# Two expert layers on one core: x's first half on ScalarE's queue, expert numbers on GpSimd's queue, and W1's second k of steps 2 and 3 in one transfer

## The chip, the cores and the metric

The kernel runs on one core of a Trainium2 chip. The metric is device time in microseconds; lower is better. The profiler's span, from the first to the last instruction, is a little shorter than the device time of the same execution.

## The reference

x has the shape (2, 1024, 256), all in float32. Each of the two batches has an expert number (0 to 7). Cut to what matters:

```
h   = gelu(x @ W1 + b1)                              # 256 -> 1024, the same W1 for both batches
y   = concat(h @ W2 + b2, h @ We[idx] + be[idx])     # 1024 -> 192, and 1024 -> 64 by the batch's expert
x   = x + y
out = x + (x @ L1[idx].T + l1b[idx])                 # 256 -> 256 by the batch's expert
```

## The kernel before

The 2048 tokens are four tiles t of 512 (NT = 4). x lies transposed, so the 256 inputs are two blocks k of 128 partitions, and the 1024 hidden values are eight blocks j. A step s = 8t + j makes one block of h: product A (x times W1, over both k) into one of four PSUM banks `a_ps`, then gelu, then product B four steps behind it into `y_ps`, and once per tile product C into `z_ps`.

Every product is done with split operands. A float32 operand w is rounded to `w_hi`, and `w_lo` is w - `w_hi`; a product is three matmuls, hi by hi, hi by lo and lo by hi. So every operand that arrives by DMA passes a rounding and a subtraction before TensorE has all of it. ScalarE (ACT) rounds most of them (`split_x_hi`, `split_w1_hi`), VectorE (DVE) rounds two pieces of W1 and some of x (`round_w1`) and does all subtractions (`split_x_lo`, `split_w1_lo`).

The order on every engine is written out by hand, with semaphores between the engines. What matters here is the start:

- W1 comes in six pieces, `W1_PIECES`, each (k0, k1, j0, j1): piece 0 is k = 0 of steps 0 and 1, piece 1 is k = 0 of steps 2 and 3, piece 2 is k = 1 of steps 0 and 1, piece 3 is k = 1 of steps 2 and 3, and pieces 4 and 5 are both k of steps 4 and 5, and 6 and 7. Pieces 0 to 3 have 128 KB each. Each has its own transfer on SyncE's (SP's) queue and its own semaphore `w1_in[n]`.
- x of tile 0, k = 0 comes in two halves of 256 tokens (128 KB each), and k = 1 in one transfer of 256 KB.
- SP issues, in order: W1 piece 0, x's first half, x's second half, W1 piece 1, x's k = 1, W1 pieces 2, 3 and 4, W2's first piece; then it waits for the expert numbers (`idx_in`) and reads the first of them, to load that expert's weights.
- The expert numbers (8 bytes) are issued by ACT, b1 (4 KB) by GpSimd (POOL). POOL then makes an identity matrix, which is wanted much later.
- TensorE (PE) does no real work until W1 piece 0 and x's first half are there and rounded. Until then `warm_up` gives it matmuls over zeros: twelve of 128 columns (L552), two of 512 (L554), and one of 512 into each of two `a_ps` banks (L556), which also clears these for what follows.
- `first_steps` then does k = 0 of steps 0 and 1 in half-width matmuls (L566, twelve in all, 256 columns each), k = 0 of steps 2 and 3, and k = 1 of steps 0 to 3 (L591 hi by hi, L594 lo of x, L596 lo of W1; 512 columns). From step 4 on, L612, L615 and L618 are product A, L633 to L635 product B, and L657 to L662 product C.
- DVE's order at the start is: round W1 piece 0 (L401), round x's first half (L465), its lo (L467), lo of W1 piece 0 (L396), lo of x's second half (L471), lo of W1 piece 1 (L396), round half of x's k = 1 (L475), lo of it (L391), lo of W1 pieces 2 and 3 (L396). ACT's is: round x's second half (L333), W1 piece 1 (L298), the other half of x's k = 1 (L337), W1 pieces 2 and 3 (L298), then the first gelu (L316).

Of the kernel before, what the change touches and what calls it, by code (L numbers as in the profile page):

```python
# [27 lines left out]
P = 128  # L28
# [6 lines left out]
HALF = TOK // 2  # L35
# [3 lines left out]

W1_PIECES = [(0, 1, 0, 2), (0, 1, 2, FIRST), (1, 2, 0, 2), (1, 2, 2, FIRST), (0, 2, FIRST, 6), (0, 2, 6, 8)]  # L40
W1_BY_DVE = (0, 4)
V_PIECES = [(0, 2), (2, 4), (4, 8)]
WE_FIRST = 4


def loads(NT, KI, SH):

    x = [("x", n, hi - lo) for n, (_, _, lo, hi) in enumerate(x_pieces(NT, KI))]
    w1 = [("w1", n, (k1 - k0) * (j1 - j0) * P) for n, (k0, k1, j0, j1) in enumerate(W1_PIECES)]
    w2 = [("w2", n, (hi - lo) * SH) for n, (lo, hi) in enumerate(V_PIECES)]  # L50
    return [w1[0], x[0], x[1], w1[1], x[2]] + w1[2:5] + [w2[0], w1[5]] + w2[1:] + x[3:]


def x_pieces(NT, KI):
    return [(0, 0, 0, HALF), (0, 0, HALF, TOK)] + [(t, k, 0, TOK) for t in range(NT) for k in range(KI) if t + k > 0]
# [10 lines left out]
def two_layer_kernel(nc, xw, idx, b1, expert_w, expert_b, out):  # L66


    _, NJ = b1.shape
    B = idx.shape[1]  # L70
    E, _, KI2 = expert_b.shape
# [13 lines left out]
    def piece(name, n):  # L85
        first = 0
        for piece_name, m, length in loads(NT, KI, SH):
            if (piece_name, m) == (name, n):
                return stretch(xw, first, length)
            first += length  # L90
# [3 lines left out]

    def w1_piece_of(k, j):
        return next(n for n, (k0, k1, j0, j1) in enumerate(W1_PIECES) if k0 <= k < k1 and j0 <= j < j1)

    def w1_hi_count(n):
        return sum((m in W1_BY_DVE) == (n in W1_BY_DVE) for m in range(n + 1))

    with ExitStack() as ctx:
# [3 lines left out]
        def sem(name):  # L105
            return ctx.enter_context(nc.semaphore(name))

        x_raw = sb("x_raw", [P, NT, KI, TOK])
        x_hi = sb("x_hi", [P, NT, KI, TOK], F32R)
        x_lo = sb("x_lo", [P, NT, KI, TOK], F32R)  # L110
        w1_raw = sb("w1_raw", [P, KI, NJ, P])
# [19 lines left out]
        idx_sb = sb("idx_sb", [1, B], I32)  # L131
# [4 lines left out]
        z_ps = [ctx.enter_context(nc.psum_tensor(f"z_ps{n}", [P, TOK], F32)) for n in range(OC)]  # L136
# [15 lines left out]
        def out_count(t, c, n):  # L152

            return OC * t + n * OC + c + 1

        idx_in = sem("idx_in")
        b1_in = sem("b1_in")
        w1_in = [sem(f"w1_in{n}") for n in range(len(W1_PIECES))]
        x_in = [[sem(f"x_in{t}_{k}") for k in range(KI)] for t in range(NT)]
        x_first_in = sem("x_first_in")  # L160
        w2_in = [sem(f"w2_in{n}") for n in range(len(V_PIECES))]
        we_in = [sem(f"we_in{b}") for b in range(B)]
# [33 lines left out]
        def w1_part(w, n):  # L196
            k0, k1, j0, j1 = W1_PIECES[n]
            return w[:, k0:k1, j0:j1]
# [7 lines left out]
        @block.sync  # L206
        def _(sp):
            def load_w1(n):
                k0, k1, j0, j1 = W1_PIECES[n]
                part = piece("w1", n)  # L210
                sp.dma_start(w1_part(w1_raw, n), part.rearrange("p (k j c) -> p k j c", k=k1 - k0, j=j1 - j0))\
                    .then_inc(w1_in[n], 16)

            def load_w2(n):
                lo, hi = V_PIECES[n]
                sp.dma_start(w2_raw[:, lo:hi].rearrange("p j c -> p (j c)"),
                             piece("w2", n)).then_inc(w2_in[n], 16)

            def load_x(t, k):
                sp.dma_start(x_raw[:, t, k], piece("x", 1 + t * KI + k)).then_inc(x_in[t][k], 16)  # L220


            load_w1(0)
            sp.dma_start(x_raw[:, 0, 0, 0:HALF], piece("x", 0)).then_inc(x_first_in, 16)
            sp.dma_start(x_raw[:, 0, 0, HALF:TOK], piece("x", 1)).then_inc(x_in[0][0], 16)
            load_w1(1)
            load_x(0, 1)
            load_w1(2)
            load_w1(3)
            load_w1(4)  # L230
            load_w2(0)

            sp.wait_ge(idx_in, 16)

            def load_expert_first(b):

                e = bass.ds(sp.value_load(idx_sb[0:1, b:b + 1], min_val=0, max_val=E - 1), 1)
                sp.dma_start(ex_raw[:, b, 0:WE_FIRST * PART],
                             expert_w[e, 0:P * WE_FIRST * PART].rearrange("e (p n) -> p (e n)", p=P)).then_inc(we_in[b], 16)
                return e  # L240

            def load_expert_rest(b, e):
                sp.dma_start(ex_raw[:, b, WE_FIRST * PART:],
                             expert_w[e, P * WE_FIRST * PART:].rearrange("e (p n) -> p (e n)", p=P)).then_inc(ex_in[b], 16)
                sp.dma_start(eb_col[:, b], expert_b[e].rearrange("e p n -> p (e n)")).then_inc(eb_in[b], 16)

            first_expert = load_expert_first(0)
            load_w1(5)
            load_w2(1)
            load_w2(2)  # L250
            load_expert_rest(0, first_expert)
            for t in range(1, NT):
                for k in range(KI):
                    load_x(t, k)
                if t < B:
                    load_expert_rest(t, load_expert_first(t))
            for t in range(NT):
                for n, cols in enumerate(columns(t, NT)):
                    if t < NT - 1:
                        for c in range(OC):  # L260
                            sp.wait_ge(o_ready, out_count(t, c, n))
                            sp.dma_start(out_part(t, c, n), o_sb[:, t % 2, c, cols]).then_inc(stored[t % 2], 16)
                    else:

                        c = OC - 1
                        sp.wait_ge(o_ready, OC * t + n + 1)
                        sp.dma_start(out_part(t, c, n), o_sb[:, t % 2, c, cols]).then_inc(stored[t % 2], 16)
            for n in range(2):
                sp.wait_ge(stored[n], 16 * OC * sum(len(columns(t, NT)) for t in range(n, NT, 2)))

        def w2_of(n):
            lo, hi = V_PIECES[n]
            return w2_raw[:, lo:hi]

        def we_of(b, n):
            lo, hi = V_PIECES[n]
            return ex_raw[:, b, 0:NJ * PART].rearrange("p (j c) -> p j c", j=NJ)[:, lo:hi]
# [3 lines left out]

        @block.gpsimd
        def _(pool):
            pool.dma_start(b1_col[:], b1).then_inc(b1_in, 16)
            nc.gpsimd.memset(ident[:], 0.0).then_inc(ident_zero, 1)
            pool.wait_ge(ident_zero, 1)
            nc.gpsimd.affine_select(ident[:], ident[:], pattern=[[-1, P]], base=0, channel_multiplier=1,
                                    compare_op=ALU.not_equal, fill=1.0).then_inc(ident_ready, 1)

        @block.scalar  # L290
        def _(act):
# [2 lines left out]
                nc.scalar.activation(x_hi[:, t, k], x_raw[:, t, k], ACT.Copy).then_inc(x_hi_ready[t][k], 1)  # L294

            def split_w1_hi(n):
                act.wait_ge(w1_in[n], 16)
                nc.scalar.activation(w1_part(w1_hi, n), w1_part(w1_raw, n), ACT.Copy).then_inc(w1_hi_ready, 1)  # L298

            def split_v_hi(b, n):  # L300
                lo, hi = V_PIECES[n]
                act.wait_ge(w2_in[n], 16)
# [23 lines left out]
                                         ACT.Copy).then_inc(x1_hi_ready, 1)  # L326


            act.dma_start(idx_sb[:], idx).then_inc(idx_in, 16)
            act.wait_ge(warm_set, 1)  # L330
            nc.scalar.activation(warm_act[:], warm_act[:], ACT.Gelu)
            act.wait_ge(x_in[0][0], 16)
# [55 lines left out]
        def _(dve):  # L388
# [5 lines left out]
            def split_w1_lo(n):  # L394
                dve.wait_ge(w1_hi_by_dve if n in W1_BY_DVE else w1_hi_ready, w1_hi_count(n))
                nc.vector.tensor_tensor(w1_part(w1_lo, n), w1_part(w1_raw, n), w1_part(w1_hi, n).bitcast(F32),  # L396
                                        ALU.subtract).then_inc(w1_lo_ready, 1)

            def round_w1(n):
                dve.wait_ge(w1_in[n], 16)  # L400
                nc.vector.tensor_copy(w1_part(w1_hi, n), w1_part(w1_raw, n)).then_inc(w1_hi_by_dve, 1)  # L401

            def split_v_lo(b, n):
# [142 lines left out]
        def _(pe):  # L546
            def warm_up():


                zeros = nc.const_aps.tensor(0.0, [P, 1], F32).bitcast(mybir.dt.bfloat16)[:, 0:1].to_broadcast([P, TOK])  # L550
                for _ in range(WARM):
                    nc.tensor.matmul(z_ps[0][:, 0:P], zeros[:, 0:P], zeros[:, 0:P], start=True, stop=True)  # L552
                for _ in range(2):
                    nc.tensor.matmul(z_ps[0][:], zeros[:, 0:P], zeros, start=True, stop=True)  # L554
                for j in range(2):
                    nc.tensor.matmul(a_ps[j][:], zeros[:, 0:P], zeros, start=True, stop=False)  # L556

            def wait_w1_hi(n):
                pe.wait_ge(w1_hi_by_dve if n in W1_BY_DVE else w1_hi_ready, w1_hi_count(n))

# [206 lines left out]
```

## Time and profile before

| | |
|---|---|
| median of 3 runs | 107.29 us (107.23 to 107.8) |
| the profiled execution | 107.21 us |
| its span | 105.4 us |
| PE busy | 101.9 us, 97% of the span |
| PE weight loads | 84.4 us, 80% |
| ACT busy | 59.0 us, 56% |
| DVE busy | 54.8 us, 52% |
| DMA | 7.17 MB, mean 68 GB/s |

A device time is 1.8 us longer than the span of the same execution. Shares are averages over the whole span; the first 8 us, where all loads come in, look different from the rest.

### The profile page before, as it was taken

What the parts mean: (1) busy time and instruction counts of PE and PEld (TensorE: products, weight loads), DVE (VectorE), ACT (ScalarE), POOL (GpSimd) and SP (SyncE); (2) the same over time, 40 slices, a digit from 0 to 9 for tenths busy, and PEclk for the clock granted to TensorE, in tenths of its full rate; (3) what the DMA queues carried; (4) which work ended last, traced back from release to release, by engine and by line L of the source; (5) the groups of instructions that cost most, each with busy time, mean ns of one, the idle gap of its engine ahead of it and who ended that gap; (6) DMA issues with size and microseconds to landing.
All of it is one profiled execution on the core that took longest, in us unless ns stands there. A gap on an engine that the chain in (4) does not pass through costs nothing.

```text
span 105.4 us, 1322 instructions
## 1 busy us (share of the span) xinstructions
PE 101.9 (97%) x478; PEld 84.4 (80%) x478; DVE 54.8 (52%) x99; ACT 59.0 (56%) x104; POOL 1.4 (1%) x7
## 2 busy tenths in 40 slices
PE   6999999999999999999999999999999999999990
PEld 5578888888888888888888888888888888888980
DVE  0768788754499670272229560254226820227941
ACT  5349998996689643444449470444448540440450
POOL 5000000000000000000000000000000000000000
PEclk9999999999999999999999999999999999999999
DMA  2989899000000000005000000004000000004114
GB/s 77 261 233 306 260 385 375 2 0 0 0 0 3 3 0 0 6 0 199 0 0 0 0 0 0 0 6 166 33 0 0 0 0 0 0 0 163 42 51 148
DMA packets 5192, 7.17 MB, mean 68 GB/s; under 512 B 834, under 2 KB 3138, under 8 KB 5186
## 3 DMA queue, kind: packets, MB, share of 16 engines
q1 hardware_dynamic: 4864, 6.82, 19.6%
q10 hardware_dynamic: 290, 0.26, 0.7%
q8 instruction: 4, 0.07, 0.3%
q0 software_dynamic: 32, 0.00, 0.1%
q14 instruction: 2, 0.02, 0.0%
HBM read 4.99 MB, written 2.10 MB: 67 GB/s over the span
## 4 chain that ended last, share of the span: by engine, by line
PE 97%; DVE 0%; issue 0%
PE y_ps L634 13%; PE y_ps L635 13%; PE y_ps L633 13%; PE a_ps L618 12%; PE a_ps L615 12%; PE a_ps L612 12%; PE z_ps L662 3%; PE z_ps L658 3%; PE z_ps L657 3%; PE a_ps L566 2%; PE a_ps L596 1%; PE z_ps L552 1%; PE a_ps L594 1%; PE a_ps L591 1%; PE z_ps L554 1%; PE a_ps L556 1%
## 5 line engine op out<-in xcount | busy, mean ns | idle before, releaser
L428 DVE TENSOR_TENSOR h_lo<-h_full,h_hi 128x512 fp32r<-128x512 f32 x32 | 22.1, 690 | 38.4 <-ACT h_full L317 38.2
L316 ACT ACTIVATE h_hi<-a_ps,b_col 128x512 fp32r<-128x512 f32 x32 | 22.1, 689 | 32.6 <-PE a_ps L618 31.9
L634 PE MATMUL y_ps<-h_hi,v_hi 128*128 128x512 f32 x60 | 23.4, 389 | 0.0
L633 PE MATMUL y_ps<-h_hi,v_lo 128*128 128x512 f32 x60 | 23.4, 389 | 0.0
L635 PE MATMUL y_ps<-h_lo,v_hi 128*128 128x512 f32 x60 | 23.3, 389 | 0.0
L317 ACT ACTIVATE h_full<-a_ps,b_col 128x512 f32<-128x512 f32 x32 | 21.9, 685 | 0.0
L618 PE MATMUL a_ps<-x_hi,w_lo 128*128 128x512 f32 x56 | 21.8, 389 | 0.0
L612 PE MATMUL a_ps<-x_hi,w_hi 128*128 128x512 f32 x56 | 21.8, 389 | 0.0
L615 PE MATMUL a_ps<-x_lo,w_hi 128*128 128x512 f32 x56 | 21.8, 389 | 0.0
L633 PEld LDWEIGHTS y_ps<-h_hi,v_lo 128*128 128x128 f32 x60 | 11.3, 188 | 2.4
L634 PEld LDWEIGHTS y_ps<-h_hi,v_hi 128*128 128x128 f32 x60 | 11.3, 188 | 2.3
L635 PEld LDWEIGHTS y_ps<-h_lo,v_hi 128*128 128x128 f32 x60 | 11.3, 188 | 2.3
L615 PEld LDWEIGHTS a_ps<-x_lo,w_hi 128*128 128x128 f32 x56 | 10.5, 188 | 2.2
L612 PEld LDWEIGHTS a_ps<-x_hi,w_hi 128*128 128x128 f32 x56 | 10.5, 188 | 2.2
L618 PEld LDWEIGHTS a_ps<-x_hi,w_lo 128*128 128x128 f32 x56 | 10.5, 188 | 2.1
L325 ACT ACTIVATE x_hi<-x_full 128x512 fp32r<-128x512 f32 (+1 forms) x10 | 5.5, 548 | 5.8 <-DVE x_full L441 3.9
L441 DVE SCALAR_TENSOR_TENSOR x_full<-y_ps,eb_col,x_raw 128x512 f32<-128x512 f32 (+1 forms) x8 | 5.2, 683 | 3.7 <-PE y_ps L635 3.6
L458 DVE TENSOR_SCALAR o_sb<-z_ps,eb_col 128x512 f32<-128x512 f32 (+1 forms) x7 | 4.7, 707 | 0.1
L447 DVE TENSOR_TENSOR x_lo<-x_full,x_hi 128x512 fp32r<-128x512 f32 (+1 forms) x8 | 4.7, 619 | 0.1
L657 PE MATMUL z_ps<-x_hi,l_lo 128*128 128x512 f32 x12 | 4.7, 389 | 0.0
L658 PE MATMUL z_ps<-x_hi,l_hi 128*128 128x512 f32 x12 | 4.7, 389 | 0.0
L391 DVE TENSOR_TENSOR x_lo<-x_raw,x_hi 128x512 fp32r<-128x512 f32 x7 | 4.6, 685 | 0.2 <-ACT x_hi L337 0.2
(81 smaller groups left out, 87.0 us busy)
## 6 DMA issues: line engine op xcount, KB each, us to landing
x_raw<-xw SPq DMA_DIRECT2D x7, 256.0 KB, 4.9
out<-o_sb SPq DMA_DIRECT2D x6, 256.0 KB, 2.1
ex_raw<-expert_w SPq DMA_DIRECT2D x2, 384.0 KB, 4.9
w_raw<-xw SPq DMA_DIRECT2D x4, 128.0 KB, 2.7
w_raw<-xw SPq DMA_DIRECT2D x2, 256.0 KB, 4.2
w_raw<-xw SPq DMA_DIRECT2D x2, 192.0 KB, 4.1
w_raw<-xw SPq DMA_DIRECT2D x1, 384.0 KB, 4.3
x_raw<-xw SPq DMA_DIRECT2D x2, 128.0 KB, 2.2
```

The source lines that it names most:

```text
L316: nc.scalar.activation(h_hi[:, s % H_SLOTS], a_ps[s % A_BANKS][:], ACT.Gelu, bias=b1_col[:, j:j + 1])
L317: nc.scalar.activation(h_full[:, s % H_SLOTS], a_ps[s % A_BANKS][:], ACT.Gelu, bias=b1_col[:, j:j + 1]).then_inc(gelu_done, 1)
L325: nc.scalar.activation(x1_hi[:, t % 2, c, cols], x1_full[:, t % 2, c, cols], ACT.Copy).then_inc(x1_hi_ready, 1)
L428: nc.vector.tensor_tensor(h_lo[:, n], h_full[:, n], h_hi[:, n].bitcast(F32), ALU.subtract).then_inc(h_ready, 1)
L612: nc.tensor.matmul(bank[:], w1_hi[:, k, j], x_hi[:, t, k], start=(k == 0), stop=False)
L615: nc.tensor.matmul(bank[:], w1_hi[:, k, j], x_lo[:, t, k], start=False, stop=False)
L618: last = nc.tensor.matmul(bank[:], w1_lo[:, k, j], x_hi[:, t, k], start=False, stop=(k == KI - 1))
L633: nc.tensor.matmul(y_ps[c][:], v_lo[:, b, j, out_cols], h_hi[:, n], start=(j == 0), stop=False)
L634: nc.tensor.matmul(y_ps[c][:], v_hi[:, b, j, out_cols], h_hi[:, n], start=False, stop=False)
L635: last = nc.tensor.matmul(y_ps[c][:], v_hi[:, b, j, out_cols], h_lo[:, n], start=False, stop=(j == NJ - 1))
L657: nc.tensor.matmul(z_ps[c][:], l1_lo[:, b, k, out_cols], hi, start=(k == 0), stop=False)
L658: nc.tensor.matmul(z_ps[c][:], l1_hi[:, b, k, out_cols], hi, start=False, stop=False)
```

## The change

- x's first half is no longer the second transfer on SP's queue. ACT issues it, as its first instruction, where it issued the expert numbers before.
- The expert numbers go by POOL's queue, ahead of b1.
- Transfers of W1 have a table of their own, `W1_LOADS`. Pieces 2 and 3 come in one transfer of 256 KB with one semaphore (and as one block in the packed input, so a partition's row in it is 2 KB long instead of 1 KB). The roundings and subtractions stay in pieces as before.
- One of the two warm-up matmuls of 512 columns (L554) is gone.

```diff
+W1_LOADS = [(0, 0), (1, 1), (2, 3), (4, 4), (5, 5)]
...
+def w1_loads():
+    return [W1_PIECES[a][:3] + W1_PIECES[b][3:] for a, b in W1_LOADS]
...
+    def w1_load_of(n):
+        return next(m for m, (a, b) in enumerate(W1_LOADS) if a <= n <= b)
...
             load_w1(0)
-            sp.dma_start(x_raw[:, 0, 0, 0:HALF], piece("x", 0)).then_inc(x_first_in, 16)
             sp.dma_start(x_raw[:, 0, 0, HALF:TOK], piece("x", 1)).then_inc(x_in[0][0], 16)
             load_w1(1)
             load_x(0, 1)
             load_w1(2)
             load_w1(3)
-            load_w1(4)
             load_w2(0)
...
         def _(pool):
+            pool.dma_start(idx_sb[:], idx).then_inc(idx_in, 16)
             pool.dma_start(b1_col[:], b1).then_inc(b1_in, 16)
...
             def split_w1_hi(n):
-                act.wait_ge(w1_in[n], 16)
+                act.wait_ge(w1_in[w1_load_of(n)], 16)
...
-            act.dma_start(idx_sb[:], idx).then_inc(idx_in, 16)
+            act.dma_start(x_raw[:, 0, 0, 0:HALF], piece("x", 0)).then_inc(x_first_in, 16)
             act.wait_ge(warm_set, 1)
...
-                for _ in range(2):
-                    nc.tensor.matmul(z_ps[0][:], zeros[:, 0:P], zeros, start=True, stop=True)
+                nc.tensor.matmul(z_ps[0][:], zeros[:, 0:P], zeros, start=True, stop=True)
```

SP's first transfers before. `w_raw` is W1 or W2 as loaded, `x_raw` is x as loaded, sizes are partitions x elements:

```order
L211 DMA w_raw<-xw 128x256
L224 DMA x_raw<-xw 128x256
L225 DMA x_raw<-xw 128x256
L211 DMA w_raw<-xw 128x256
L220 DMA x_raw<-xw 128x512
L211 DMA w_raw<-xw 128x256 x2
L211 DMA w_raw<-xw 128x2x256
L216 DMA w_raw<-xw 128x384
L237 TENSOR_LOAD idx_sb
```

SP's first transfers in the changed kernel, the same place of the program:

```order
L221 DMA w_raw<-xw 128x256
L235 DMA x_raw<-xw 128x256
L221 DMA w_raw<-xw 128x256
L230 DMA x_raw<-xw 128x512
L221 DMA w_raw<-xw 128x512
L221 DMA w_raw<-xw 128x2x256
L226 DMA w_raw<-xw 128x384
L246 TENSOR_LOAD idx_sb
```

One transfer has left the front of this queue, and two of 128x256 have become one of 128x512, so everything behind the first stands one place earlier and what is behind W1 piece 3 two places.

POOL's queue in the changed kernel, from its first transfer on; before, the first of these rows was ACT's first and the rest stood as here:

```order
L293 DMA idx_sb<-idx 1x2x1
L294 DMA b_col<-b 128x8
L295 MEMSET ident 128x128
L297 ISA
L297 AFFINE_SELECT ident<-ident 128x128
```

POOL's other work moved behind one more transfer that it issues itself.

## Rows read from the trace of the kernel before

**Rows 1.** Page, the chain that ended last: shares of the span by engine.

```profile
PE 97%; DVE 0%; issue 0%
```

**Rows 2.** Timeline of PE: start us, duration us, engine, line, operation, count.

```profile
2.03 1.06 PE L554 MATMUL z_ps<-const-float32-0.0 128*128 128x512 bf16 x2
2.88 1.04 PE L556 MATMUL a_ps<-const-float32-0.0 128*128 128x512 bf16 x2
...
3.78 0.36 PE L566 MATMUL a_ps<-x_hi,w_hi 128*128 128x256 f32 x1
...
4.15 0.39 PE L566 MATMUL a_ps<-x_lo,w_hi 128*128 128x256 f32 x1
...
4.38 0.28 PE L566 MATMUL a_ps<-x_lo,w_hi 128*128 128x256 f32 x1
...
4.49 0.29 PE L566 MATMUL a_ps<-x_hi,w_hi 128*128 128x256 f32 x1
...
4.62 0.28 PE L566 MATMUL a_ps<-x_hi,w_hi 128*128 128x256 f32 x1
```

**Rows 3.** The chain in order of time, k = 1 of step 0: start us, us.

```profile
7.24 0.24 PE a_ps L594
7.48 0.33 PE a_ps L596
7.81 0.23 PE a_ps L591
```

**Rows 4.** Timeline of DVE; brackets: idle before it, and its releaser.

```profile
2.81 0.29 DVE L401 CAST w_hi<-w_raw 128x256 fp32r<-128x256 f32 x1 [1.92 <-DMA w_raw<-xw]
3.34 0.29 DVE L465 CAST x_hi<-x_raw 128x256 fp32r<-128x256 f32 x1 [0.24 <-DMA x_raw<-xw]
...
5.78 0.29 DVE L475 CAST x_hi<-x_raw 128x256 fp32r<-128x256 f32 x1 [0.43 <-DMA x_raw<-xw]
6.23 0.69 DVE L391 TENSOR_TENSOR x_lo<-x_raw,x_hi 128x512 fp32r<-128x512 f32 x1 [0.15 <-ACT x_hi L337]
6.83 0.95 DVE L396 TENSOR_TENSOR w_lo<-w_raw,w_hi 128x256 fp32r<-128x256 f32 x2
```

**Rows 5.** Timeline of ACT, the same columns.

```profile
6.13 0.42 ACT L298 ACTIVATE w_hi<-w_raw 128x256 fp32r<-128x256 f32 x1
6.91 0.42 ACT L298 ACTIVATE w_hi<-w_raw 128x256 fp32r<-128x256 f32 x1 [0.37 <-DMA w_raw<-xw]
7.91 0.69 ACT L316 ACTIVATE h_hi<-a_ps,b_col 128x512 fp32r<-128x512 f32 x1 [0.58 <-PE a_ps L596]
```

**Rows 6.** Timeline of the issues on SP's and ACT's queues.

```profile
0.75 0.39 SPq L211 DMA_DIRECT2D w_raw<-xw  x1
0.76 0.52 ACTq L329 DMA_DIRECT2D idx_sb<-idx  x1
1.20 0.42 SPq L224 DMA_DIRECT2D x_raw<-xw  x1
...
2.61 0.44 SPq L220 DMA_DIRECT2D x_raw<-xw  x1
...
3.10 1.59 SPq L211 DMA_DIRECT2D w_raw<-xw  x3
```

**Rows 7.** DMA issues at 1.1 to 1.3 us: queue, count, KB, us to landing.

```profile
w_raw<-xw SPq DMA_DIRECT2D x1, 128.0 KB, 2.0
x_raw<-xw SPq DMA_DIRECT2D x1, 128.0 KB, 2.1
...
b_col<-b POOLq DMA_DIRECT2D x1, 4.0 KB, 2.4
```

**Rows 8.** Windows: stretch us, busy by engine, PEclk, DMA share, GB/s.

```profile
1.70:3.80 2.10, 2.10 (x10) 0.82 (x8) 0.71 (x3) 1.09 (x2) 0.70 (x3) 1.00 0.85 231
...
4.40:5.60 1.20, 1.20 (x11) 1.20 (x11) 0.83 (x3) 0.42 (x1) 0.00 (x0) 1.00 1.06 335
```

**Rows 9.** Timeline of POOL.

```profile
1.24 0.66 POOL L284 DMA_DIRECT2D b_col<-b  x1 [0.78 <-POOLq L751]
...
2.36 0.28 POOL L287 TENSOR_SCALAR_AFFINE_SELECT ident<-ident 128x128 f32<-128x128 f32 x1 [0.24 <-POOL ident L285]
```

More of the change, by code:

```diff
@@ L48, in loads @@
     x = [("x", n, hi - lo) for n, (_, _, lo, hi) in enumerate(x_pieces(NT, KI))]
-    w1 = [("w1", n, (k1 - k0) * (j1 - j0) * P) for n, (k0, k1, j0, j1) in enumerate(W1_PIECES)]
+    w1 = [("w1", n, (k1 - k0) * (j1 - j0) * P) for n, (k0, k1, j0, j1) in enumerate(w1_loads())]
     w2 = [("w2", n, (hi - lo) * SH) for n, (lo, hi) in enumerate(V_PIECES)]
-    return [w1[0], x[0], x[1], w1[1], x[2]] + w1[2:5] + [w2[0], w1[5]] + w2[1:] + x[3:]
+    return [w1[0], x[0], x[1], w1[1], x[2]] + w1[2:4] + [w2[0], w1[4]] + w2[1:] + x[3:]
+def w1_loads():
+    return [W1_PIECES[a][:3] + W1_PIECES[b][3:] for a, b in W1_LOADS]
 def x_pieces(NT, KI):
@@ L157, in two_layer_kernel @@
         b1_in = sem("b1_in")
-        w1_in = [sem(f"w1_in{n}") for n in range(len(W1_PIECES))]
+        w1_in = [sem(f"w1_in{n}") for n in range(len(W1_LOADS))]
         x_in = [[sem(f"x_in{t}_{k}") for k in range(KI)] for t in range(NT)]
@@ L208, in load_w1 @@
             def load_w1(n):
-                k0, k1, j0, j1 = W1_PIECES[n]
+                k0, k1, j0, j1 = w1_loads()[n]
                 part = piece("w1", n)
-                sp.dma_start(w1_part(w1_raw, n), part.rearrange("p (k j c) -> p k j c", k=k1 - k0, j=j1 - j0))\
+                sp.dma_start(w1_raw[:, k0:k1, j0:j1], part.rearrange("p (k j c) -> p k j c", k=k1 - k0, j=j1 - j0))\
                     .then_inc(w1_in[n], 16)
@@ L247, in _ @@
             first_expert = load_expert_first(0)
-            load_w1(5)
+            load_w1(4)
             load_w2(1)
@@ L399, in round_w1 @@
             def round_w1(n):
-                dve.wait_ge(w1_in[n], 16)
+                dve.wait_ge(w1_in[w1_load_of(n)], 16)
                 nc.vector.tensor_copy(w1_part(w1_hi, n), w1_part(w1_raw, n)).then_inc(w1_hi_by_dve, 1)
@@ L738 @@
     parts = {"x": [xT[t, :, k, lo:hi] for t, k, lo, hi in x_pieces(NT, KI)],
-             "w1": [w1[:, k0:k1, j0:j1] for k0, k1, j0, j1 in W1_PIECES],
+             "w1": [w1[:, k0:k1, j0:j1] for k0, k1, j0, j1 in w1_loads()],
              "w2": [w2[:, lo:hi] for lo, hi in V_PIECES]}
```

## The prediction, made before the changed kernel ran

> **What bounds the kernel now.** I read the chain that ended last first. It lies on PE for 97% of the span, with nothing for DVE and nothing for issue [rows 1]. So a change pays only if it moves the whole stream of matmuls, and the whole edit sits in the first 8 us. I therefore read PE's timeline there. The reader is to see three things in it.
>
> First, the warm-up matmuls start 0.43 us apart ((2.88 - 2.03) / 2), which is the 1.2 GHz level for 512 columns, and the last of the four therefore frees PE at 2.88 + 2 x 0.43 = 3.74. The first real matmul starts at 3.78 [rows 2]. Its data are ready only just before: DVE's rounding of x's first half ends at 3.34 + 0.29 = 3.63 [rows 4], and 0.15 later PE begins. So two limits stand side by side there, and removing either alone gives at most the few hundredths between them.
>
> Second, the half-width matmuls at 4.15 and 4.38 are 0.23 apart, the ones at 4.49 and 4.62 only 0.13 [rows 2]. The granted clock stands at 1.00 in that whole stretch [rows 8], so the pitch is the row to go by: 256 columns at the 1.2 GHz level take 0.21, and PE went to the 2.4 GHz level at about 4.45.
>
> Third, in k = 1 of step 0 one piece of the chain, L596, takes 0.33 where its neighbours take 0.23 [rows 3]. It is the one that needs lo of W1 piece 2. DVE starts both subtractions of pieces 2 and 3 at 6.83 and ends them 0.95 later, so the first ends at about 6.83 + 0.42 = 7.25 (the 0.42 is that of the same size on ACT [rows 5]; two in 0.95 agrees). PE lost 0.10 there.
>
> **The change, term by term.**
>
> *The start.* SP issued W1 piece 0 at 0.75 and x's first half at 1.20; they landed 2.0 and 2.1 later, at 2.75 and 3.30 [rows 6, 7]. Now ACT issues x's half at 0.76, the moment at which it issued the expert numbers [rows 6]. If both transfers land as if alone, at 2.75 and 2.86, DVE rounds at 2.81 and 3.10 and is done at 3.39, and PE starts 0.15 later, at 3.54. With a bit of overlap between the two roundings it could be 3.50. That is the early bound, and PE is free then only because one warm-up matmul of 0.43 is gone: the remaining ones end at 3.31. The late bound: the 16 DMA engines were already 0.85 busy at 231 GB/s from 1.70 to 3.80 [rows 8], so at full share they move 231 / 0.85 = 272. Two transfers of 128 KB are 262 KB and take 0.96 us together. The landing of the second came 0.55 after the first with one queue, so the data began near 1.65, the pair is through at about 2.61, and lands 0.45 to 0.5 later, at 3.1. If they share evenly, W1 piece 0 lands 0.35 later than before, DVE rounds from 3.15 to 3.73, and PE starts at 3.88, which is 0.10 later than before.
>
> What is a start worth? Until 4.45 PE runs at the low level, where a half-width matmul takes 0.21; it is paid back later at 0.12 to 0.13 each. So an earlier start is worth 0.12 / 0.21 = 0.57 of itself: at the early bound (3.78 - 3.50) x 0.57 = 0.16, say 0.20 at most; at the late bound it costs 0.10. The middle is 3.69, worth 0.05. I count 0, because the next term overrides it.
>
> The Trainium skill, "DMA: Bandwidth & Descriptors", section "Issuing engines are not separate DMA queues", says that transfers from several issuing engines interleave on the same 16 engines, and that a second issuer saves only its sequencer's time. By that rule alone the start would be the late bound, 0.10 lost; the 0.85 share above points the same way without deciding it.
>
> *One transfer for W1 pieces 2 and 3.* This is the term on which I rest the sum. Before, ACT rounded piece 2 at 6.13, behind x's k = 1, without a wait, and piece 3 at 6.91 after waiting 0.37 for its data [rows 5]. So piece 3 landed at about 6.86, and piece 2 by 6.13. Now piece 2 is there only when both are. The chain after the landing is: 0.05 to ACT's start, 0.42 rounding, 0.04, 0.42 subtraction on DVE, all from the rows named. Before, its end was at 7.25. Bounds for the joint landing: the late one is that of piece 3 before, 6.86, as the bytes ahead of it are the same and the engines were full; then lo is ready at 6.86 + 0.93 = 7.79, and everything behind is 7.79 - 7.25 = 0.54 later. The early one: SP issued piece 2 at 3.10, and the issues were some 0.46 apart (1.20 after 0.75), so it goes out near 2.61 [rows 6], with the row length of 2 KB: the stretch with mostly such rows moved 335 GB/s [rows 8] where the one with 1 KB rows moved 231, which saves 262 / 272 - 262 / 335 = 0.18 at most. That gives 6.86 - 0.46 - 0.18 = 6.22, and 7.15 for lo, 0.10 earlier than before. I take 6.40, the head start of one issue alone: lo at 7.33, 0.08 later than before. I choose it because the head start shows in issue rows, while bytes ahead and longer rows pull in opposite directions. At 6.40 whatever the start has gained is waited away here. In front of it, x's k = 1 (there at DVE's start at 5.78, after a wait of 0.43 [rows 4]) comes no later than before, and its subtraction from 6.23 to 6.92 stays ahead of PE. Piece 3, rounded right behind piece 2, has its lo 0.42 later and isn't wanted before another five matmuls of 0.23.
>
> *The rest is hidden.* The expert numbers leave by POOL: one issue of 0.66 from 1.24 and some 2.4 to land [rows 7, 9] is 3.64, and SP wants them only after its last issue before the wait, near 5. If that cover were gone, W1 pieces 4 and 5 would come late. b1 is issued 0.66 later and lands near 1.90 + 2.4 = 4.3; the first gelu that needs it runs at 7.91 [rows 5]. SP is two issues shorter ahead of its wait, so all that is behind (W1 piece 4 and on) comes up to 0.9 earlier and can only help: nothing there was waited for by PE. ACT's table load follows its issue of 0.52 as before. The warm-up matmul itself costs nothing to drop beyond what is said of the start.
>
> *Sum.* 107.21 (profiled) + 0 + 0.08 = 107.29. The median of the runs shown is 0.08 above the profiled one, so I say 107.3.
>
> **The rivals.**
>
> A. *The gain is kept.* The joint transfer lands by 6.2, the 0.10 of waiting at L596 is gone and the early start is kept: -0.20 - 0.10 = -0.30, 106.9. For it: the queue has a head start and longer rows. Against: the DMA engines were full.
>
> B. *The joint landing becomes the wait.* It lands at 6.86 as piece 3 did, and PE stands at L596 of step 0 for 0.54: 107.75 from the profiled time, 107.83 from the median. It ends as a slowdown from a landing of 6.86 on. For it: eight 128 KB units have to come through the same engines. Against: 0.46 of earlier issue.
>
> C. *The clock.* PE has one warm-up matmul less and idles between 3.31 and its start, 0.2 to 0.5 us. If PE therefore stays at 1.2 GHz longer, each us of stream that is left there costs 0.5; a rise 1.1 us later costs 0.54, and one three us later 1.5, so 107.8 to 108.8. Against: before the rise at 4.45 PE has been at work from 0.8 on in both kernels, and the gap is small.
>
> D. *DVE and POOL collide.* POOL's last identity operation took 0.28 at 2.36 and was over before DVE's first rounding [rows 4, 9]. With a further issue of 0.66 ahead of it, it runs at 3.02 to 3.30, upon DVE's roundings. If it goes first, x_hi is 0.28 later: 0.16 of the stream, 107.45. No row before shows such an overlap, so the bounds are 0 and 0.28.
>
> The Trainium skill, "SBUF — State Buffer", section "Who interferes with whom", says that GpSimd and a DVE instruction in a two-port mode or with two SBUF inputs exclude each other for a whole instruction, whoever came first. By that rule D is real, at the price above.
>
> **How the numbers follow.** Chances: my forecast (start somewhat earlier, given back at L596, from -0.15 to +0.35) 0.57 with D in it; A 0.18; B 0.14; C 0.06; something else that saves more than half a us, as the clock rising sooner, 0.05. From A to B is 106.9 to 107.83. The range is 106.85 to 107.9; what is outside is most of C, the last case, and the tail of B. A measurement of this kernel tells about 0.5%, or 0.54 us, from no change. Slower by more than that takes B in full or C: half of B and most of C, with a little of D on top, 0.15. Faster takes the last case and a part of A with luck, 0.08. The same is 0.77.
>
> **What would show it.** In the profile after: L566 starts at 3.5 to 3.9, DVE's two first roundings stand back to back, the pitch falls from 0.21 to 0.12 near 4.45, ACT waits for `w_raw` ahead of piece 2 and not ahead of piece 3, and the chain has a piece of L596 in step 0 that is longer than 0.23 by 0.1 to 0.3. It would be wrong if W1 piece 0 lands after 3.2, if L596 shows no wait, if the pitch stays at 0.2 beyond 5 us, or if DVE waits for POOL.

## The result: 1.3% slower, and where the time went

| | median of 6 runs | all | ratio to before |
|---|---|---|---|
| before | 107.41 us | 107.23 to 107.8 | |
| changed | 109.09 us | 108.11, 108.29, 108.81, 109.37, 109.55, 109.57 | 1.0129 (1.0094 to 1.0165) |

Ratios here and below leave out executions that lie more than 1.5% above the fastest of their kernel; where just these are the point, all times are told. I had forecast 107.3 with a range up to 107.9, so the prediction was wrong: the change is slower, and by more than any case to which I gave a real chance. The profiled execution took 108.29, span 106.4, and so shows 1.0 us of the loss, not the further 1.2 of the three slowest (109.37 to 109.57).

The timeline of PE after, in the columns of [rows 2]:

```profile
2.03 0.63 PE L563 MATMUL z_ps<-const-float32-0.0 128*128 128x512 bf16 x1
2.45 1.06 PE L565 MATMUL a_ps<-const-float32-0.0 128*128 128x512 bf16 x2
...
3.96 0.77 PE L575 MATMUL a_ps<-x_hi,w_hi 128*128 128x256 f32 x2 [0.44 <-DVE x_hi L475]
...
4.52 0.63 PE L575 MATMUL a_ps<-x_lo,w_hi 128*128 128x256 f32 x2
...
4.95 0.44 PE L575 MATMUL a_ps<-x_hi,w_hi 128*128 128x256 f32 x2
...
5.23 0.64 PE L575 MATMUL a_ps<-x_hi,w_lo 128*128 128x256 f32 x4
...
5.97 0.50 PE L600 MATMUL a_ps<-x_hi,w_hi 128*128 128x512 f32 x1
6.30 0.40 PE L603 MATMUL a_ps<-x_lo,w_hi 128*128 128x512 f32 x1
...
7.23 0.39 PE L605 MATMUL a_ps<-x_hi,w_lo 128*128 128x512 f32 x1
7.88 0.47 PE L600 MATMUL a_ps<-x_hi,w_hi 128*128 128x512 f32 x1 [0.26 <-ACT w_hi L308]
8.19 0.39 PE L603 MATMUL a_ps<-x_lo,w_hi 128*128 128x512 f32 x1
8.42 0.40 PE L605 MATMUL a_ps<-x_hi,w_lo 128*128 128x512 f32 x1
8.65 0.39 PE L600 MATMUL a_ps<-x_hi,w_hi 128*128 128x512 f32 x1
```

The same places before:

```profile
5.46 0.40 PE L591 MATMUL a_ps<-x_hi,w_hi 128*128 128x512 f32 x1
5.69 0.40 PE L594 MATMUL a_ps<-x_lo,w_hi 128*128 128x512 f32 x1
...
6.62 0.39 PE L596 MATMUL a_ps<-x_hi,w_lo 128*128 128x512 f32 x1
...
7.65 0.39 PE L591 MATMUL a_ps<-x_hi,w_hi 128*128 128x512 f32 x1
```

PE starts at 3.96 instead of 3.78, idle for 0.44 before it. The low level of the clock lasts until after 4.95 (the four at 5.23 are 0.12 apart, those from 4.52 to 4.95 still 0.21). So the first 512-column matmul stands at 5.97 instead of 5.46: 0.18 of that is the later start and 0.33, the larger part, nearly all the later rise of the clock. It is the first to use W1 piece 1, whose rounding ended only at 5.92, and the next one follows after 0.33 instead of 0.23, which I read as 0.10 more of waiting. Of k = 0 the last matmul stands at 7.23; before it stood at 6.62. Then PE waits for the rounding of W1 piece 2 and starts k = 1 at 7.88; the first matmul of step 1 there stands at 8.65, before at 7.65 (the chain of [rows 3] lists it at 7.81, by another reckoning of starts). That is 0.61 lost in k = 0 and 0.39 more at the wait, 1.0 in all, and it is never given back: span 106.4 against 105.4.

DVE and ACT after, answering [rows 4, 5]:

```profile
3.31 0.29 DVE L411 CAST w_hi<-w_raw 128x256 fp32r<-128x256 f32 x1 [2.43 <-DMA w_raw<-xw]
3.52 0.29 DVE L475 CAST x_hi<-x_raw 128x256 fp32r<-128x256 f32 x1
...
5.50 0.42 ACT L308 ACTIVATE w_hi<-w_raw 128x256 fp32r<-128x256 f32 x1 [1.30 <-DMA w_raw<-xw]
...
6.63 0.29 DVE L485 CAST x_hi<-x_raw 128x256 fp32r<-128x256 f32 x1 [0.26 <-DMA x_raw<-xw]
...
7.32 0.72 ACT L308 ACTIVATE w_hi<-w_raw 128x256 fp32r<-128x256 f32 x2 [0.27 <-DMA w_raw<-xw]
...
7.77 0.76 DVE L406 TENSOR_TENSOR w_lo<-w_raw,w_hi 128x256 fp32r<-128x256 f32 x2
```

What comes by DMA is mostly later (x's second half, at 3.78 against 3.93, is not): W1 piece 0 is rounded at 3.31 (2.81 before), x's k = 1 at 6.63 (5.78), W1 piece 2 at 7.32 (6.13). The landings, from the stretches of issue 0.7 to 0.9, 1.6 to 1.75, 2.05 to 2.3 and 2.55 to 2.7 us (KB, us from issue to landing):

```profile
w_raw<-xw SPq DMA_DIRECT2D x1, 128.0 KB, 2.5
x_raw<-xw ACTq DMA_DIRECT2D x1, 128.0 KB, 2.7
...
w_raw<-xw SPq DMA_DIRECT2D x1, 128.0 KB, 3.8
...
x_raw<-xw SPq DMA_DIRECT2D x1, 256.0 KB, 4.5
...
w_raw<-xw SPq DMA_DIRECT2D x1, 256.0 KB, 4.7
```

The first two share the engines and land at 3.25 and 3.47, where one after the other had landed at 2.75 and 3.30 [rows 6, 7]: the second one is later too. W1 piece 1, issued at 1.66, comes at 5.5. The windows, as [rows 8], with one more:

```profile
1.70:3.80 2.10, 1.81 (x9) 0.63 (x6) 0.49 (x2) 1.00 (x3) 1.29 (x4) 1.00 1.02 233
3.40:4.40 1.00, 0.56 (x3) 0.47 (x3) 0.96 (x4) 0.42 (x1) 0.00 (x0) 1.00 0.75 54
4.40:5.60 1.20, 1.20 (x10) 1.20 (x10) 0.54 (x2) 0.10 (x1) 0.00 (x0) 1.00 0.79 273
```

From 1.7 to 3.8 no more bytes move here than with one queue (233 against 231 GB/s). And from 3.4 to 4.4 there is nearly a pause, 54 GB/s at a share of 0.75: the engines count as busy and few bytes come through. The kernel before had this dip too, and moved 198 in the same window:

```profile
3.40:4.40 1.00, 1.00 (x6) 0.55 (x4) 0.97 (x4) 0.42 (x1) 0.00 (x0) 1.00 1.06 198
```

### The profile page after: what moved, and what is told of

It is laid out like the page before. It is cut to its first block, busy times and chain, and to the rows that moved or that the text cites. A ratio compares the mean times of both kernels' runs of the same rounds, so it can differ in the third digit from the quotient of the medians.

```text
span 106.4 us, 1319 instructions
## 1 busy us (share of the span) xinstructions
PE 102.2 (96%) x477; PEld 84.7 (80%) x477; DVE 54.7 (51%) x99; ACT 58.9 (55%) x104; POOL 1.9 (2%) x8
## 4 chain that ended last, share of the span: by engine, by line
PE 90%; DMA 4%; SPq 2%; DVE 0%; issue 0%; ACT 0%
PE y_ps L643 13%; PE y_ps L644 13%; PE y_ps L642 13%; PE a_ps L627 12%; PE a_ps L624 12%; PE a_ps L621 12%; DMA w_raw<-xw 4%; PE z_ps L671 3%; PE z_ps L667 3%; PE z_ps L666 3%; PE a_ps L600 1%; PE a_ps L603 1%; PE a_ps L605 1%; SPq L221 1%; PE a_ps L693 0%; DVE o_sb L468 0%
```

## The experiments

Names: a_ runs start from the changed kernel, b_ runs from the kernel before. Each was timed in five rounds.

| run | x's first half | expert numbers | pieces 2, 3 | warm-up 512s | median us | ratio (95%) | above 109 us |
|---|---|---|---|---|---|---|---|
| changed | ACT | POOL | joint | 1 | 109.09 | 1.0129 (1.0094 to 1.0165) | 3 of 6 |
| a_warm2 | ACT | POOL | joint | 2 | 108.54 | 1.0072 (1.0049 to 1.0096) | 0 of 8 |
| a_warm3 | ACT | POOL | joint | 3 | 108.27 | 1.0048 (1.0018 to 1.0077) | 0 of 7 |
| a_idx_act | ACT | ACT | joint | 1 | 109.65 | 1.0156 (1.0111 to 1.0202) | 5 of 6 |
| a_idxact_w2 | ACT | ACT | joint | 2 | 108.25 | 1.0050 (1.0023 to 1.0078) | 0 of 10 |
| a_x_sp | SP | POOL | joint | 1 | 107.68 | 1.0005 (0.9977 to 1.0033) | 0 of 12 |
| a_split | ACT | POOL | apart | 1 | 107.92 | 1.0037 (1.0014 to 1.0060) | 1 of 12 |
| a_split_w2 | ACT | POOL | apart | 2 | 107.99 | 1.0043 (1.0019 to 1.0067) | 0 of 12 |
| b_x_act | ACT | ACT | apart | 2 | 107.80 | 1.0000 (0.9974 to 1.0026) | 0 of 12 |
| b_x_act_late | ACT, second | ACT, first | apart | 2 | 108.27 | 1.0023 (1.0000 to 1.0047) | 4 of 12 |
| b_joint | SP | ACT | joint | 2 | 108.07 | 1.0019 (0.9995 to 1.0044) | 0 of 12 |
| b_warm1 | SP | ACT | apart | 1 | 108.04 | 1.0015 (0.9992 to 1.0037) | 3 of 13 |
| b_warm0 | SP | ACT | apart | 0 | 108.48 | 1.0110 (1.0067 to 1.0153) | 1 of 6 |
| b_idx_pool | SP | POOL | apart | 2 | 107.55 | 0.9994 (0.9973 to 1.0015) | 0 of 12 |

The medians are over all executions of a run; the kernel before had 107.63 to 107.87 beside these runs, so ratios compare better than medians. The last column counts the executions above 109 us. Those of b_warm1, b_x_act_late and a_split are not in the ratio, those of the other runs are; with all executions counted, the means of the three lie 0.6, 0.7 and 0.45 us above before (0.55%, 0.68%, 0.42%). Of each run one execution was profiled.

### The warm-up

```diff
-                nc.tensor.matmul(z_ps[0][:], zeros[:, 0:P], zeros, start=True, stop=True)
+                for _ in range(2):        # a_warm2; a_warm3: range(3); b_warm1 and b_warm0: one and none
+                    nc.tensor.matmul(z_ps[0][:], zeros[:, 0:P], zeros, start=True, stop=True)
```

a_warm2: 

> The changed kernel with the second 512-column warm-up matmul back (four in all, so PE's warm-up ends near 3.74 instead of 3.3 us). Theory 1 (the transfers are late, the clock follows from them): the loads land as in the changed kernel, with W1 piece 1 near 5.5 us and the joint piece near 7.3, so the time stays about 1 us above before, near 108.3. Theory 2 (the missing matmul costs, because PE idles 0.4 us ahead of its first real matmul and its clock rises later): the pitch of the half-width matmuls falls to 0.12 near 4.45 again and the spread of 108.1 to 109.6 shrinks; the median comes down by 0.5 to 1.3 us.

a_warm3: 

> The changed kernel with three 512-column matmuls ahead of the two that clear banks (one had, the kernel before two), so PE is at work until about 4.17, past the arrival of late data near 3.7 to 4.2. Theory W (idle time of PE ahead of the real work is what makes its clock rise a step later): no run above 109, median 108.2 to 108.6, as with two or better. Rival: the rise does not follow the warm-up; some runs stay near 109.5.

b_warm1: 

> The kernel before with only the one warm-up matmul removed. Theory 1: no transfer moves, PE idles 0.43 us ahead of its start at 3.78; 107.3 to 107.5, with the rise of the clock where it was. Theory 2: the clock rises 0.5 us or more later, and the time is 0.3 to 1.5 us above before, with a spread as wide as that of the changed kernel.

b_warm0: 

> The kernel before with both matmuls of 512 columns over zeros taken out, so PE's warm-up ends near 2.9 and it idles some 0.9 us before its first real matmul. Theory W: if 0.4 us of idle gave 3 slow executions in 13, this gives many more; median above 109, most runs near 109.6. Rival (those three were chance): median 107.7 to 108.0.

With the matmul back, eight executions of a_warm2 lay between 108.08 and 108.80, seven of a_warm3 between 107.75 and 108.85; the group near 109.5 is gone. With it taken from the kernel before, ten of thirteen executions were as usual (107.42 to 108.31) and three took 109.61, 109.62 and 109.74. With both taken out the fastest was 108.27, one was 109.57. So Theory 2, called W later, holds for the group near 109.5; my expectation of b_warm0 (most runs near 109.6) was too high. So was that of a_warm2: its pitch was to fall near 4.45 again, and in the profile (108.65) it fell only near 6.7, after PE had started at 4.21 and had been idle for 0.26:

```profile
5.62 1.05 PE L576 MATMUL a_ps<-x_hi,w_lo 128*128 128x256 f32 x4
...
6.82 0.39 PE L601 MATMUL a_ps<-x_hi,w_hi 128*128 128x512 f32 x1
7.04 0.39 PE L604 MATMUL a_ps<-x_lo,w_hi 128*128 128x512 f32 x1
```

Four matmuls of 256 columns from 5.62 are 0.21 apart, and 512 columns take 0.22 from 6.82. The profile of b_warm1 was of one of its three long executions, and shows what they are:

```profile
8.45 0.63 PE L593 MATMUL a_ps<-x_lo,w_hi 128*128 128x512 f32 x1
8.88 0.63 PE L595 MATMUL a_ps<-x_hi,w_lo 128*128 128x512 f32 x1
9.30 0.48 PE L590 MATMUL a_ps<-x_hi,w_hi 128*128 128x512 f32 x1
9.62 0.39 PE L593 MATMUL a_ps<-x_lo,w_hi 128*128 128x512 f32 x1
9.85 0.40 PE L595 MATMUL a_ps<-x_hi,w_lo 128*128 128x512 f32 x1
```

512 columns are 0.43 apart until 9.3, the 1.2 GHz level, and 0.23 from 9.62 on: the rise came between 9.3 and 9.6, in place of 4.45. The granted clock stands at 1.00 all the while, so it doesn't show this; the pitch does.

All runs together bear Theory W out. The seventeen executions above 109 us come from six kernels, and these are the six whose profile shows PE idle for 0.31 to 0.65 us right before its first real matmul (b_warm1 0.31, a_split 0.36, the changed kernel 0.44, b_x_act_late 0.54, a_idx_act 0.64, b_warm0 0.65). In the other eleven runs it is 0.26 at most, and none of 121 executions is above 109. More idle time is not more long executions (b_warm0 has one of six), and within the first group the rise stands anywhere from near 5.0 to near 9.5, so what decides a single execution stays open.

### Who issues what

```diff
-            pool.dma_start(idx_sb[:], idx).then_inc(idx_in, 16)          # a_idx_act, a_idxact_w2
+            act.dma_start(idx_sb[:], idx).then_inc(idx_in, 16)           # behind x on ACT
...
-            act.dma_start(x_raw[:, 0, 0, 0:HALF], piece("x", 0)).then_inc(x_first_in, 16)
+            sp.dma_start(x_raw[:, 0, 0, 0:HALF], piece("x", 0)).then_inc(x_first_in, 16)   # a_x_sp
```

b_x_act and b_x_act_late make the move of x's first half in the kernel before, with the expert numbers behind it or ahead of it on ACT's queue; b_idx_pool moves the expert numbers alone.

a_idx_act: 

> The changed kernel with the expert numbers issued by ACT behind x's first half, so that GpSimd issues b1 alone and 0.66 us earlier. Theory 1a (the second GpSimd transfer and the later b1 make the hole in the DMA traffic at 3.4 to 4.3 us): no hole, or one as short as before; W1 piece 1 lands near 4.4 instead of 5.5, and the time comes down by about 0.8 us. Theory 1b (two hardware queues at once make it): the hole stays, the time stays near that of the changed kernel.

a_x_sp: 

> The changed kernel with x's first half back as SP's second transfer; the expert numbers stay on GpSimd's queue, W1 pieces 2 and 3 stay joint, one warm-up matmul less. Theory 1a: the hole stays and the time stays near that of the changed kernel. Theory 1b: the hole goes, W1 piece 0 lands at 2.75 again and the time is within 0.3 us of before.

b_x_act: 

> The kernel before with one thing changed: x's first half is ACT's first transfer, beside SP's first, and the expert numbers follow on ACT's queue. W1 pieces 2 and 3 are apart and all four 512-column warm-up matmuls are there. Theory Q (two hardware queues that start together make every first load late): W1 piece 0 lands near 3.25 to 3.5 instead of 2.75, W1 piece 1 near 5.5 instead of 4.4, and the time is 0.7 to 1.0 us above before. Rival J (the cost needs the joint transfer): W1 piece 0 lands late but the time is within 0.4 us of before.

b_x_act_late: 

> As the run with x's first half on ACT's queue, but behind the expert numbers there, so that it is issued near 1.3 us, half a microsecond after SP's first transfer, about when SP issued it before. Theory Q1 (it is the simultaneous start of two queues that hurts): W1 piece 0 lands at 2.75 to 2.9, and the time is within 0.4 us of before. Theory Q2 (any big transfer on a second queue hurts): W1 piece 1 still lands after 5 us and the time stays 0.7 us or more above before.

b_idx_pool: 

> The kernel before with only the expert numbers moved to GpSimd's queue ahead of b1. Theory N (they have no part in it): within 0.15 us of before, 107.6 to 107.8, with DVE's first roundings where they were. Rival P: 107.9 or more, with DVE's or the DMA's rows moved at 2.8 to 3.6 us.

Putting x's first half back on SP takes the whole loss away (a_x_sp, 1.0005), so Theory 1b holds and 1a falls: moving the expert numbers back didn't help (a_idx_act), and moving them alone costs nothing (b_idx_pool). But Theory Q erred on the price: in b_x_act the loads were as late as Q said (W1 piece 0 at 3.4, piece 1 at 5.6), and the ratio is 1.0000. How most executions hid the delay is not shown. The one that was profiled took 108.36, as long as any of the twelve, and had lost 1.2 us by the first matmul of step 1's k = 1 (8.83; 7.65 before), with PE's start at 4.09 and the low pitch kept until about 6.7:

```profile
4.09 0.77 PE L566 MATMUL a_ps<-x_hi,w_hi 128*128 128x256 f32 x2
...
5.51 1.05 PE L566 MATMUL a_ps<-x_hi,w_lo 128*128 128x256 f32 x4
...
8.83 0.39 PE L591 MATMUL a_ps<-x_hi,w_hi 128*128 128x512 f32 x1
```

Late issue on ACT's queue (b_x_act_late) didn't help either. There both pieces of W1 were sooner, as Q1 said (piece 0 landed 2.1 after its issue again, piece 1 was rounded from 4.69), but x's half took 2.7 and came at 4.0. PE was idle before it, and the clock rose only near 8.1:

```profile
4.47 0.76 PE L566 MATMUL a_ps<-x_hi,w_hi 128*128 128x256 f32 x2 [0.54 <-DVE x_hi L465]
...
8.02 0.47 PE L596 MATMUL a_ps<-x_hi,w_lo 128*128 128x512 f32 x1
8.33 0.40 PE L591 MATMUL a_ps<-x_hi,w_hi 128*128 128x512 f32 x1
```

That execution took 109.22, and four of twelve took 109.22 to 109.84, with both warm-up matmuls in place. So neither Q1 nor Q2 describes it whole; whichever part of the pair is on the second queue, the pair is not sooner.

a_idx_act and a_idxact_w2 differ in the one warm-up matmul, and in their profiles W1 piece 0 and x's first half came at the same moment (W1 piece 1 did not: it was rounded from 5.62 and from 4.77). First a_idx_act, then a_idxact_w2:

```profile
4.15 0.77 PE L575 MATMUL a_ps<-x_hi,w_hi 128*128 128x256 f32 x2 [0.64 <-DVE x_hi L475]
...
8.56 0.63 PE L603 MATMUL a_ps<-x_lo,w_hi 128*128 128x512 f32 x1
8.98 0.63 PE L605 MATMUL a_ps<-x_hi,w_lo 128*128 128x512 f32 x1
```

```profile
4.14 0.47 PE L576 MATMUL a_ps<-x_hi,w_hi 128*128 128x256 f32 x2 [0.20 <-DVE x_hi L475]
...
5.08 0.64 PE L576 MATMUL a_ps<-x_hi,w_lo 128*128 128x256 f32 x4
5.56 0.40 PE L576 MATMUL a_ps<-x_lo,w_hi 128*128 128x256 f32 x2
```

Idle 0.64 against 0.20, start 4.15 against 4.14. The first still has 512 columns 0.42 apart at 8.98; the second has 256 columns 0.12 apart (0.48 for four) at 5.1. Their profiled executions took 109.89 and 108.31.

### The joint transfer

```diff
-W1_LOADS = [(0, 0), (1, 1), (2, 3), (4, 4), (5, 5)]
+W1_LOADS = [(n, n) for n in range(6)]          # a_split, a_split_w2, with one load_w1 more on SP
```

a_split_w2: 

> The changed kernel with W1 pieces 2 and 3 in a transfer each again and both 512-column warm-up matmuls; it differs from the kernel before only in who issues x's first half and the expert numbers. Theory J (late first loads are covered until the joint piece, and only it turns them into a wait): 107.7 to 107.9, within 0.3 us of before, though W1 piece 0 lands near 3.3 and piece 1 near 5.5. Rival P (the expert numbers on GpSimd's queue cost): 108.2 or more.

a_split: 

> As the run just named, but with one 512-column warm-up matmul less, as in the changed kernel. Theory W (data near 3.3 instead of 2.75 and a warm-up that ends at 3.3 leave PE idle, and its clock rises a step late in some executions): a spread from 107.6 to above 109, the median 108.2 to 109.3. Rival: as with both warm-up matmuls, no run above 108.6.

a_idxact_w2: 

> The changed kernel with the expert numbers behind x on ACT's queue and both 512-column warm-up matmuls; it differs from the kernel of x's first half on ACT's queue alone (107.8) by the joint transfer only. Theory J: 108.4 to 108.7, like the changed kernel with that warm-up, so the joint transfer costs 0.6 to 0.9 us here. Rival P: 107.8 to 108.1.

b_joint: 

> The kernel before with only W1 pieces 2 and 3 in one transfer. Theory of the prediction: the joint landing near 6.4 to 6.9 us makes PE wait at k = 1 of step 0, 0.1 to 0.5 us above before, 107.7 to 108.1. Rival: within 0.1 us of before, as the longer rows pay for the waiting.

The joint transfer costs 0.2% by itself (b_joint, an interval that touches 1) and 0.3 to 0.5 points where the loads are late (1.0072 against 1.0043; 1.0050 against 1.0000), less than Theory J's 0.6 to 0.9 us. The intervals of each pair overlap, so that it costs more there than by itself is not shown. The wait that my prediction named is there in b_joint, and it is the joint landing, but it stands one place earlier than I said, at hi by hi (L601), for `w_hi` and not for `w_lo`:

```profile
PE a_ps L601 <- ACT w_hi L308: 0.7, 1, 0.7
```

The landings of x's k = 1 and the joint piece there, issued at 2.61 and 3.09 on the one queue:

```profile
x_raw<-xw SPq DMA_DIRECT2D x1, 256.0 KB, 4.0
...
w_raw<-xw SPq DMA_DIRECT2D x1, 256.0 KB, 4.3
```

So they came at 6.6 and 7.4, as late as in the changed kernel and without a second queue. In a_x_sp, also with one queue, the joint piece was rounded from 6.83. Landings this far back differ by half a us between these two, whose loads on SP's queue are the same.

Theory W fared badly in a_split: with one warm-up matmul and pieces apart, only one execution in twelve lay above 109 (109.77), and the ratio is that of a_split_w2 (1.0037 against 1.0043).

### What is issued ahead

```diff
             load_w1(1)
+            sp.wait_ge(x_first_in, 16)             # a_sp_wait_w2, b_wait_x; b_wait_w1: w1_in[0]
             load_x(0, 1)
```

a_sp_wait_w2 is a_warm2 with this line, b_wait_x and b_wait_w1 are b_idx_pool with it.

a_sp_wait_w2: 

> The changed kernel with both 512-column warm-up matmuls, and with SP waiting for x's first half to land (near 3.5 us) before it issues x's k = 1 and all that follows. Theory D (too much issued ahead delays W1 piece 1 and makes the pause near 4 us): W1 piece 1 lands near 4.6 instead of 5.5, the pause at 3.5 to 4.4 shows only the missing issues; the time is 108.3 or less in spite of the later issues. Rival (the pause is not from the depth): W1 piece 1 lands as late as before this edit, x's k = 1 lands after 7 us, and the time is 109 or more.

b_wait_w1: 

> The kernel before with the expert numbers on GpSimd's queue, and SP waiting for W1 piece 0 (near 2.8 us) before it issues x's k = 1. Theory D: x's k = 1 and W1 pieces 2 and 3 land no later than before though they are issued 0.2 to 0.3 us later; 107.3 to 107.6. Rival (one queue alone is not hurt by depth): they land 0.2 to 0.3 later and the time is 107.6 to 107.9.

b_wait_x: 

> The same with the wait on x's first half (near 3.3 us), so x's k = 1 is issued 0.7 us later than before. Theory D: it lands within 0.2 us of before, 107.4 to 107.7. Rival: it lands 0.5 us or more later, PE waits at k = 1 of step 0, and the time is 107.9 to 108.3.

a_sp_wait_w2 took 107.88, ratio 1.0033 (1.0013 to 1.0052), where a_warm2 has 1.0072. Landings of W1 piece 1 and x's k = 1, first of a_warm2 (issued at 1.67 and 2.14), then with the wait (issued at 1.66 and 3.66):

```profile
w_raw<-xw SPq DMA_DIRECT2D x1, 128.0 KB, 4.1
...
x_raw<-xw SPq DMA_DIRECT2D x1, 256.0 KB, 4.9
```

```profile
w_raw<-xw SPq DMA_DIRECT2D x1, 128.0 KB, 3.0
...
x_raw<-xw SPq DMA_DIRECT2D x1, 256.0 KB, 2.6
```

Issued 1.5 us later, x's k = 1 landed 0.8 us earlier (6.26 against 7.04), and W1 piece 1 landed 1.1 earlier. But a_warm2 is the latest of its kind: in the changed kernel and a_warm3, with the same transfers, x's k = 1 was rounded from 6.63 and 6.38 and W1 piece 1 from 5.50 and 5.51. And in a_idxact_w2, which has no such wait, W1 piece 1 was rounded from 4.77, about as early as with it (4.71). So what the profiles bear out is that x's k = 1 lost nothing by its later issue; that the wait brought W1 piece 1 forward is likely and not shown. The rate from 3.4 to 4.4 us was low with the wait too (139 GB/s against 124). With one queue the wait changes nothing that can be measured: b_wait_w1 107.73, ratio 0.9987 (0.9960 to 1.0014), b_wait_x 107.81, 0.9997 (0.9971 to 1.0024). Neither, nor b_idx_pool, beats the kernel before.

## Why the prediction was wrong, by its own steps

- *What bounds the kernel.* Right: all of the loss came in ahead of 8.65, on PE's stream.
- *The start.* This is the first step that failed, and I had counted it as 0. The bound "the pair lands at 3.1" counted bytes through engines at full share and a tail of 0.45 to 0.5; they landed at 3.25 and 3.47, so PE started at 3.96, past my late bound of 3.88. I read the share of 0.85 as room for 15% more; the share went to 1.02 and the rate stayed at 233. The sentence of the Trainium skill ("DMA: Bandwidth & Descriptors", "Issuing engines are not separate DMA queues") that transfers of several issuers interleave on the same engines was the better guide, and the trace agrees: 2.5 and 2.7 for the pair, no faster in total.
- *What a start is worth.* This failed too. I let the clock rise at 4.45 whatever the start, and so priced the late bound at 0.10 (by my own factor of 0.57 it would have been 0.06). The rise moved with it, to about 5.0, and 0.18 of later start became 0.51 by the first 512-column matmul.
- *The joint landing.* The mechanism was right (ACT waits ahead of piece 2, PE at k = 1), the size wrong. I bounded it at 6.86, because the bytes ahead of it were the same. It landed at 7.3 and PE lost 0.39 there on top of 0.61. The bound was one landing read from one execution, and it does not hold even with one queue: in b_joint the joint piece came at 7.4. x's k = 1, which was to come "no later than before", came 0.85 later here, and 0.9 later in b_joint. Same bytes in the same order is no bound on landing. How much of the delay the second queue adds this far back, the runs do not show.
- *The signs.* Two of the four that I had named for being wrong came: W1 piece 0 landed after 3.2, at 3.25, and L596 (now L605) shows no wait in step 0, as PE waited one place earlier, for `w_hi`.
- *Rival B* came true in kind, with this higher price. *Rival D* did not show: POOL's operation ran at 2.95 to 3.23, DVE's first rounding started at 3.31 behind its DMA, and b_idx_pool cost nothing. There DVE's first rounding took 0.41 in place of 0.29 beside POOL's operation, as the rule of the Trainium skill ("SBUF — State Buffer", "Who interferes with whom") would have it; it went unnoticed, since x's first half was rounded from 3.30, no later than before (3.34).
- *Rival C*, at 0.06, was the worst misjudgement. I argued that PE's gap was small. It was 0.66 wide by the modelled starts (3.30 to 3.96), because the data were late and the warm-up short at once, and half of the executions are near 109.5. That these are a late rise of the clock is shown in b_warm1 and in the twin profiles, and supported by a_warm2, a_warm3 and b_x_act_late; no profile of the changed kernel itself caught one. A smaller late rise is in its profiled execution as well.
- *The sum.* I added the terms, and that is the failure behind the others. The changed kernel is a_x_sp plus the move of x's first half. All edits but that one cost 0.05% together (a_x_sp, 0.9977 to 1.0033), that one alone costs 0.00% (b_x_act, 0.9974 to 1.0026), and all of them cost 1.29% (1.0094 to 1.0165). So they are not terms of a sum. My reading is that the late data and the other edits use up the same slack; no run shows that slack by itself. Step by step back, it is 1.0129, then 1.0072 with the warm-up matmul back, 1.0043 with the pieces apart too, and 1 with the issuers as before; the first two of these steps lie within overlapping intervals, the last (0.19 to 0.67) is clear. Of the warm-up matmul alone it is not shown that company makes it dearer: taken from the kernel before, with all thirteen executions counted, it costs 0.55%, about as much as here (0.57).

Open: why a_split, with the same warm-up and nearly the same start as the changed kernel (3.88), kept its clock in eleven of twelve executions, while the changed kernel had three of six near 109.5. Six executions are few. Open too is the low rate near 4 us: from 3.4 to 4.4 us the profiles with x's half on ACT's queue have 54 to 251 GB/s, the others 152 to 227.

## What to carry to other kernels

A second hardware queue did not bring the first loads sooner. In the nine profiles where both queues start together W1 piece 0 is rounded from 3.23 to 3.56, with one queue from 2.79 to 2.97; and x's half, from 3.44 at the earliest, is later too (3.30 to 3.39 with one). When edits lie around one stall, cost them together, because a loss that is hidden alone is paid in company. And a warm-up of PE should reach to the latest plausible arrival of the data, since the price of a gap (1.2 to 2 us here, in some executions) is far above that of a surplus matmul (0.43 us at the low level, if anything).

## What was unexpected of the hardware

- With 0.43 us less of warm-up three executions in thirteen took 2 us longer, and in the one that was profiled the clock's rise had moved from 4.45 to past 9.3 us; the granted clock stood at 1.00 throughout.
- All seventeen executions above 109 us come from kernels whose profile shows PE idle for 0.31 us or more before its first real matmul, and none from those with 0.26 or less.
- With two queues the DMA share rose from 0.85 to 1.02 and the rate did not (231, 233 GB/s). Over all profiles the rate from 1.7 to 3.8 us is 215 to 270 GB/s with x's half on ACT's queue (270 in b_x_act) and 215 to 240 without.
